# The flat part of the last tile: one store of 128 rows, or 16 copies of 1 to 15 and of 8 rows

**Profile.** One profiled execution on the slowest core, in us unless ns is written; L12 is line 12 of the kernel. 1 busy time (PEld: TensorE's weight loads), 2 busy tenths in 40 slices (PEclk: granted clock), 3 DMA queues, 4 the chain that ended last, 5 costly groups with the idle time before them and its releaser, 6 DMA issues.

```text
span 154.2 us, 5655 instructions
## 1 busy us (share of the span) xinstructions
PE 127.6 (83%) x2584; PEld 117.5 (76%) x2584; DVE 73.6 (48%) x178; ACT 70.1 (45%) x153; POOL 3.7 (2%) x10
## 2 busy tenths in 40 slices
PE   0399999869979995989979998999899989853850
PEld 0398999859869985979869897988789979753840
DVE  4044746444654663455455563646356373740320
ACT  3045366427471565345562654554633737332310
POOL 1000000000002000000001000000001000000010
PEclk9999999999999999999999999999999999998576
DMA  5999999999999999999999999999999999998305
GB/s 151 445 416 445 417 438 410 441 410 431 420 420 373 401 430 394 421 416 424 423 427 423 419 416 429 420 423 420 413 420 424 409 394 417 427 410 355 146 25 187
DMA packets 5543, 59.85 MB, mean 388 GB/s; under 512 B 592, under 2 KB 592, under 8 KB 1552
## 3 DMA queue, kind: packets, MB, share of 16 engines
q1 hardware_dynamic: 4752, 56.63, 88.3%
q0 software_dynamic: 768, 2.88, 4.8%
HBM read 28.31 MB, written 31.19 MB: 386 GB/s over the span
## 4 chain that ended last, share of the span: by engine, by line
PE 73%; issue 9%; DMA 7%; ACT 5%; DVE 2%; SPq 1%; POOLq 0%; DVEq 0%
PE gram_ps L170 36%; PE tr_ps L156 29%; PE tr_ps L183 9%; DMA tile_x<-in_x_dram 7%; ACT gram L222 2%; DVE pairs L239 2%; ACT gram L217 1%; ACT xT L208 1%; SPq L109 1%; POOLq L42 0%; DVEq L42 0%; DVEq L232 0%; POOLq L81 0%
## 5 line engine op out<-in xcount | busy, mean ns | idle before, releaser
L170 PE MATMUL gram_ps<-xT 128*53 128x52 f32 x2048 | 59.0, 214 | 7.6 <-issue 7.5
L170 PEld LDWEIGHTS gram_ps<-xT 128*53 128x53 f32 x2048 | 54.0, 129 | 13.6 <-issue 11.3
L156 PE MATMUL tr_ps<-ident,tile_x 128*128 128x128 f32 x432 | 56.9, 285 | 8.8 <-DMA tile_x<-in_x_dram 6.5
L156 PEld LDWEIGHTS tr_ps<-ident,tile_x 128*128 128x128 f32 x432 | 49.2, 146 | 11.1 <-issue 9.0
L208 ACT COPY xT<-tr_ps 128x512 f32<-128x512 f32 x64 | 39.2, 638 | 37.5 <-PE tr_ps L156 37.0
L208 DVE COPY xT<-tr_ps 128x384 f32<-128x384 f32 x64 | 34.4, 557 | 38.7 <-PE tr_ps L156 36.5
L217 ACT COPY gram<-gram_ps 117x416 f32<-117x416 f32 x16 | 8.1, 506 | 29.0 <-PE gram_ps L170 29.0
L183 PE MATMUL tr_ps<-ident,gram 117*128 117x117 f32 x104 | 15.7, 314 | 4.4 <-ACT xT L208 2.2
L217 DVE COPY gram<-gram_ps 117x416 f32<-117x416 f32 x16 | 9.5, 592 | 20.6 <-PE gram_ps L170 20.6
L222 DVE COPY gram<-gram_ps 26x416 f32<-26x416 f32 x32 | 18.7, 584 | 0.8
L183 PEld LDWEIGHTS tr_ps<-ident,gram 117*128 117x128 f32 x104 | 14.3, 212 | 5.8 <-issue 4.6
(11 more groups left out here) (1 smaller groups left out, 0.1 us busy)
## 6 DMA issues: line engine op xcount, KB each, us to landing
out_dram<-tile_x SPq DMA_DIRECT2D x16, 1728.0 KB, 47.8
tile_x<-in_x_dram SPq DMA_DIRECT2D x15, 1728.0 KB, 23.6
out_dram<-pairs POOLq DMA_DIRECT2D x4, 702.0 KB, 13.5
tile_x<-in_x_dram SPq DMA_DIRECT2D x1, 896.0 KB, 5.4
tile_x<-in_x_dram SPq DMA_DIRECT2D x1, 832.0 KB, 6.9
```

Of the source, the lines that this page charges most:

```text
L156: last = nc.tensor.transpose(tr_ps[fill % 2][:, half, f - f0, :], tile_x[t % slots][:, f, :], ident[:])
L170: last = nc.tensor.matmul(gram_ps[u][HALF_ROW * h:HALF_ROW * h + half_rows, q, 0:half_cols], two.rearrange("p b f -> p (b f)")[:, 1:HALF * ...
```

**Timings so far.**

| What | Value |
|---|---|
| median of 3 runs | 155.71 us (154.54 to 158.93) |
| time of the profiled execution | 156.05 us |
| its span | 154.2 us |
| TensorE busy with matmuls | 127.6 us (83%) |
| VectorE busy, ScalarE busy | 73.6 us (48%), 70.1 us (45%) |
| packets of the hardware queue (SyncE's transfers) | 4752, 56.63 MB |
| packets of the software queue (GpSimd's transfers) | 768, 2.88 MB |
| memory read, written | 28.31 MB, 31.19 MB |

**Task.**

```python
def _L0_rec_ref(embeddings):                       # (2048, 27, 128) float32
    _TRIU_I, _TRIU_J = np.triu_indices(27, k=1)
    interactions = jnp.einsum('bfd,bgd->bfg', embeddings, embeddings)
    flat_interactions = interactions[:, _TRIU_I, _TRIU_J]      # 351 pairs
    flat_embeddings = embeddings.reshape(B, -1)                # 3456 values
    return jnp.concatenate([flat_embeddings, flat_interactions], axis=1)
```

**Modification.** The last tile is still loaded and computed as before. Its flat part no longer goes from its slot to the output: 15 transfers of 1, 2, ... 15 rows and one of 8 copy it from x in memory to the output in memory. They stand where the store stood in SyncE's order and wait for no load. Each has a semaphore of its own, and the end of the program waits for all of them.

```diff
+    steps = list(range(1, 16))
+    steps.append(P - sum(steps))
...
+        step_stored = [sem(f"step_stored{n}") for n in range(len(steps))]
...
-            for t in range(late, tiles):
+            for t in range(late, tiles - 1):
                 store(t)
+
+            row = (tiles - 1) * P
+            for n, count in enumerate(steps):
+                sp.dma_start(out[row:row + count][:, 0:flat],
+                             x[row:row + count].rearrange("p f d -> p (f d)")).then_inc(step_stored[n], 16)
+                row += count
             for s in range(min(2, supers)):
                 sp.wait_ge(pairs_stored[s], 16 * ((supers - s + 1) // 2))
             for s in range(slots):
-                sp.wait_ge(x_stored[s], 16 * ((tiles - s + slots - 1) // slots))
+                sp.wait_ge(x_stored[s], 16 * ((tiles - 1 - s + slots - 1) // slots))
+            for stored in step_stored:
+                sp.wait_ge(stored, 16)
```

**Forecast.** The prediction took the matrix engine's chain to bound the kernel, with the stores close behind. It added 0 to 1.5 us, likeliest near 1, to 155.71 us, giving 156.7 us in a range of 154.3 to 160.5.

**Effect.** Run time went up by 0.93%.

| | before | after |
|---|---|---|
| median | 155.66 us (154.11 to 158.93, 10 runs) | 156.53 us (156.40 to 157.06, 10 runs) |
| ratio to before | | 1.0093, 95% interval 1.0061 to 1.0126 |
| profiled execution, span | 156.05 us, 154.2 us | 156.43 us, 154.3 us |

The change costs a little under 1%. The runs have also drawn together: they lie within 0.7 us, where those of before are spread over several. Runs over 1.5% above the fastest of their kernel are left out of every ratio, 2 of the 10 for the kernel before and none for the change; with all runs the medians differ by 0.87 us, 0.6%.

The account below looks back on a forecast made before the run.

Parts of the forecast that it names:

- The chain of the matrix engine bounds the kernel, and the change leaves it alone.: Kernel's end: matrix engine's chain sets the time, stores close behind; its pauses of 2.76 and 1.68 us stay untouched.
- Nothing is won by reading x from memory and not waiting for a load, and the issues fit in the backlog.: SyncE's stores: last issued by 100.4 us, far ahead of landing, so no load wait is saved and sixteen issues fit.
- The flat part has about 3 us to spare.: Flat stores before the pairs store: engines nearly idle after 147 us, pairs fill them from 150.6; about 3 us spare.
- A transfer of few rows uses as many engines as rows, always the same first ones.: Last tile's flat copies: each copy occupies as many engines as it has rows, always the same first ones.
- The first engine gets 16 rows, is the one that ends last, and ends between 144.7 and 151 us.: Last tile's flat copies: the first engine ends between 144.7 us, if among the early ones, and 151 us, if latest.
- the predicted mechanism: Last tile's flat copies: uneven load makes the first engine, with 16 rows where the store gave 8, end last.
- The pairs store then waits up to 1.5 us.: Pairs store at the end: waits on the first engine, adding 0 to 1.5 us, likeliest near 1.
- The way to the slower side, a row from memory at double price,: Flat copies: 1.04 us per row, flat part ends near 157, time about 161 us; chance 0.22 for slower by over 2%.

**Why the time was predicted nearly right, by way of the wrong engine.**

**The main cause.** The kernel slows by 0.87 us (155.66 to 156.53 us) because the fifth of the sixteen transfer engines, which lags behind the others when it comes to the last tile, gets 12 rows of the last tile where the store gave every engine 8. (It is the fifth because the part that lands last is missing in the copies of up to 4 rows and there in every copy of 5 or more.) Four more rows at 0.53 us are 2.1 us, and its last rows land at 151.88 us, not 149.78. Packets of the pairs store, issued at 149.31 us and spread over all engines, stand between and behind them, so that store ends late on one engine alone: fifteen of its parts have landed by 153.36 us, the last one lands at 153.84 us. With other row counts in sixteen copies, in the profiled executions (the last two columns are of all runs):

| rows on the fifth engine (most on any engine) | last flat row lands | fifteen parts of the pairs have landed | their last part lands | fastest run | median, ratio to before |
|---|---|---|---|---|---|
| 8 (8), the store | 149.78 us | 153.72 us | 153.72 us | 154.11 us | 155.66 us |
| 8 (16), copies of 4 and 12 | 149.89 us | 153.39 us | 153.40 us | 154.20 us | 156.06 us, 1.0008 (0.9963 to 1.0052) |
| 12 (15), the change | 151.88 us | 153.36 us | 153.84 us | 156.40 us | 156.53 us, 1.0093 (1.0061 to 1.0126) |
| 16 (16), copies of 8 | 153.94 us | 153.44 us | 155.90 us | 158.40 us | 158.62 us, 1.0209 (1.0151 to 1.0267) |

In these four the time follows the fifth engine's rows and not the fullest engine's. From 12 to 16 rows the last landing moves by 2.06 us and the median by 2.09 us: there the time is the late engine's work plus a fixed rest. From 8 to 12 rows the landing moves by 2.10 us and the median by only 0.87 us, because part is taken up by the gap that this engine had before the pairs store came. The gap shows in the time from the last flat rows to the last of the pairs: 3.9 and 3.5 us where the pairs' own store ends the program, 2.0 us where the late engine does.

This also explains the steady times. The late engine sets a floor, which can be added up for the change: 151.88 us for the flat rows, 2.4 us to the end of the span, 2.1 us between span and measured time, 156.4 us; no run is under 156.40 us. With the same 2.4 us and each kernel's own time outside the span the sum is 154.0 us for the kernel before, 154.4 us for the copies of 4 and 12 and 158.4 us for the copies of 8; their fastest runs took 154.11, 154.20 and 158.40 us. Before, most runs lie above this floor. There the matrix engine's chain and then the pairs store end the program, and they vary from run to run; that they do so in most runs is read from the spread of the times, since one run alone of that kernel was traced.

**Point by point.**

- *The chain of the matrix engine bounds the kernel, and the change leaves it alone.* Right for the kernel before and for the chain itself: its last pauses are 2.76 and 1.68 us before and after, and the pairs store is issued at 149.43 and 149.31 us. But after the change the late engine ends the program and not the chain.
- *Nothing is won by reading x from memory and not waiting for a load, and the issues fit in the backlog.* Right: SyncE spent 19.3 us on the sixteen issues, from 99.0 to 118.2 us, and the first copies came to be moved at 136.8 us.
- *The flat part has about 3 us to spare.* This was misread. It was taken from shares in tenths, where one engine of sixteen prints as 0. The GB/s of the same slices show a lone engine (22 GB/s) until 148.75 us, and the last part lands at 149.78 us. The pairs' packets come about a microsecond later, from 150.7 us: that was the room.
- *A transfer of few rows uses as many engines as rows, always the same first ones.* Right, but for the copy of one row, which is cut into 16 pieces: the packet counts show how many engines, and the landings fit that they are the same first ones.
- *The first engine gets 16 rows, is the one that ends last, and ends between 144.7 and 151 us.* This is the step that failed. It has 15 rows and one small piece, and it is one of the early engines: both parts of the copy of 2 rows had landed by 138.56 us, and the 14 rows that then remain to the first engine take 7.4 us, to about 146 us. What ends last is the late fifth engine with 12 rows, at 151.88 us. Even with 32 rows on the first engine (one copy of 17 rows, the others of 7 and 8) the kernel took 158.47 us, where the predicted mechanism gives 164.8; and with 16 rows on the first four engines but 8 on the fifth it took no more than before. The prediction looked for the engine with the most rows; but the engines come to the copies over a spread of 8 us (the sixteen pieces of the one-row copy start between 136.8 and 144.8 us), as much as 15 rows take, so an engine's lag counts as much as its rows.
- *The pairs store then waits up to 1.5 us.* Near in size, by luck: the sum named 151 us as the flat part's latest end, and the true one is 151.88 us, on another engine. So 156.7 us was predicted and 156.53 us measured. Two errors cancelled: the room was taken about 2 us too large, and the rows added to a possibly latest engine were eight where the latest got four. Eight more rows on the fifth engine, in sixteen copies of 8 rows, took 158.62 us.
- *The way to the slower side, a row from memory at double price,* did not come: the queue's share stayed at 88%, and sixteen even copies from memory to memory had runs down to 154.74 us. Storing the same few rows from on-chip memory was the slower way, 158.86 us.

About 0.2 us of the difference lies outside the span: measured time less span is on average 1.82 and 1.87 us for the kernel before in two sets of runs, and 2.06 us for the change. All kernels with sixteen more semaphores show 2.02 to 2.09 us, those with no loss in the span too. Whether the semaphores, their waits or the instructions cost it was not tried. Nor was it tried why the fifth engine lags, so this stays open. The engines carry other work than flat rows: the page of the kernel before has 20 packets of an instruction queue, which take 0.9% of the engines' time, about 1.1 us each; which engines moved them the records do not say.

**What to carry to other kernels.**

A transfer ends with its slowest engine, so read the landing of each engine's part, not the mean share: a lone engine at 22 GB/s is invisible in tenths. Here uneven transfers cost nothing while the engines that got more rows stayed ahead (16 rows on each of four early ones), and the extra rows' full time, once the room was used up, when they fell on the one that was behind (2.1 us for four rows). Enough rows make any engine the last: with 32 the first engine ended at 154.16 us, after the fifth. When a change pins the end to a steady resource, runs draw together; a median that moves by half a per cent can hide that all the quick runs are gone.

**What the runs showed of the hardware.**

- The sixteen engines do not stay in step, though each gets the same rows: in the kernel before the parts of an early load of 128 rows land within 1.29 us (10.95 to 12.24), those of the first store within 4.00 us (52.69 to 56.69), those of the last store within 8.36 us (141.42 to 149.78). In the kernels whose row counts can tell (the change, the same rows stored from on-chip memory, copies of 4 and 12), the landings fit the fifth engine as the latest.
- A row of 13,824 B takes an engine 0.53 us whether it comes from on-chip memory in a store of 128 rows or from memory. In the 9 us in which transfers of 1 to 15 rows were stored from on-chip memory it took 0.68 us on average, up to 3.14 us.
- One row copied from memory to memory was spread over 16 engines in pieces of 864 B; one row stored from on-chip memory went to one engine.
